# Second attention: the query's rotary add on VectorE through PSUM, the low half of a head's output by TensorE and ScalarE

## The diff under test

With `scan_beside`, VectorE computes the whole rotation of the queries: it writes the cosine part back into the PSUM bank of the projection, waits for its own results, and adds the sine part from there into `qr`. GpSimd adds only the keys. The low half of a head's output no longer comes from VectorE. TensorE multiplies the high half with the negative identity `negb` and accumulates it into the head's bank, and ScalarE copies what is left out, with the bias again. Both follow the high half's copy. `negb` moves to a place of the region that the attention leaves alone. Without a scan beside it the attention is as before.

```diff
+POOL_ROPE = (1,)
...
+            by_pool = POOL_ROPE if scan_beside else (0, 1)
+            by_dve = [w for w in range(2) if w not in by_pool]
...
                     def scores(h):
 
-                        pe.wait_ge(s_["rope_f"], 2 * (h + 1))
+                        if by_pool:
+                            pe.wait_ge(s_["rope_f"], len(by_pool) * (h + 1))
+                        for w in by_dve:
+                            pe.wait_ge(s_["a_free"], a_pos["qk", h, w] + 1)
...
+                    def subtract_hi(h):
+
+                        pe.wait_ge(s_["o_hi"], h + 1)
+                        nc.tensor.matmul(PS[:, 7], negb, op_at(h // G2)[:, 0, h % G2], start=False, stop=True,
+                                         skip_group_check=True).then_inc(s_["o_rest"], 1)
...
                                 project_qk(s + 1, 0 if wos else 1)
+                            if s >= 3 and scan_beside:
+                                subtract_hi(s - 3)
                             if turning:
                                 turn(s - 2, 2)
...
                             if 2 <= s < H2 + 2:
                                 turn_out(s - 2, 2)
+                            if s >= 3 and scan_beside:
+                                act.wait_ge(s_["o_rest"], h + 1)
+                                nc.scalar.activation(op_at(h // G2)[:, 1, h % G2], PS[:, 7], ACT.Identity,
+                                                     bias=col("bv2", h)).then_inc(s_["o_lo"], 1)
...
                         src = full_a()
-                        if s:
-                            dve.wait_ge(s_["rope_f"], 2 * (s - 1) + w + 1)
+                        if s and w in by_pool:
+                            dve.wait_ge(s_["rope_f"], len(by_pool) * (s - 1) + by_pool.index(w) + 1)
                         bias = col("bk2" if w else "bq2", s)
-                        nc.vector.scalar_tensor_tensor(rp[:, w], src, bias, ropet[:, 0], ALU.add,
-                                                       ALU.mult).then_inc(*own.one())
                         half = P // 2
+                        if w in by_pool:
+                            nc.vector.scalar_tensor_tensor(rp[:, w], src, bias, ropet[:, 0], ALU.add,
+                                                           ALU.mult).then_inc(*own.one())
                         for a, z in ((0, half), (half, 0)):
-                            sem = Af.one() if z == 0 else (s_["rope_in"], 1)
+                            sem = own.one() if w in by_dve else Af.one() if z == 0 else (s_["rope_in"], 1)
                             nc.vector.scalar_tensor_tensor(
                                 rother[w][a:a + half], halves(src)[z:z + half], bias[z:z + half],
                                 halves(ropet[:, 1])[z:z + half], ALU.add, ALU.mult).then_inc(*sem)
+                        if w in by_dve:
+                            dve.wait_ge(*own.now())
+                            nc.vector.scalar_tensor_tensor(src, src, bias, ropet[:, 0], ALU.add,
+                                                           ALU.mult).then_inc(*own.one())
+                            dve.wait_ge(*own.now())
+                            if s >= 2:
+                                dve.wait_ge(s_["b_full"], 2 * (s - 1))
+                            nc.vector.tensor_tensor(halves(qr[:, s % 2, w]), halves(src), rother[w],
+                                                    ALU.add).then_inc(*Af.one())
...
-                            if 3 <= s < STEPS - 1:
+                            if s >= 3 and not scan_beside:
                                 out_lo(s - 3)
                             for i in units:
                                 scan(i)
...
-                            if s == STEPS - 1:
-                                out_lo(s - 3)
```

More of the change, by code:

```diff
@@ L212 @@
 rope_lo nmax2 exp2 sum_inv p_norm o_hi o_lo router_in router_exp comb hm_hi hm_lo x_added dve_own
-pe_split pe_lo neg_ident act_own m_full g_free gelu y_free w_full w_free x2_out x2_in
+pe_split pe_lo neg_ident o_rest act_own m_full g_free gelu y_free w_full w_free x2_out x2_in
 """.split()
@@ L393, in scores_at @@
             return PS[:, 2, 0:P] if t == 0 else PS[:, 2, P:3 * P] if t == 1 else PS[:, 1 + t, 0:P * (t + 1)]
-        negb, _ = carve(at_on + 3 * S, [P], BF16)
+        negb, _ = carve(at_hm + KC * S + S, [P], BF16)
         def split_bank(n):
@@ L1650, in _ @@
                                 inputs(scans[s])
-                            for w in range(2 if s < H2 else 0):
-                                pool.wait_ge(s_["rope_in"], 2 * s + w + 1)
+                            for i, w in enumerate(by_pool if s < H2 else ()):
+                                pool.wait_ge(s_["rope_in"], len(by_pool) * s + i + 1)
                                 pool.wait_ge(s_["a_free"], a_pos["qk", s, w] + 1)
```

## What the kernel has to compute

```python
def _rotate_half(x):
    x1, x2 = jnp.split(x, 2, axis=-1)
    return jnp.concatenate((-x2, x1), axis=-1)
...
q = q * cos + _rotate_half(q) * sin
k = k * cos + _rotate_half(k) * sin
scores = jnp.einsum('bhqd,bhkd->bhqk', q, k) / math.sqrt(HD)
...
probs = jax.nn.softmax(scores.astype(jnp.float32), axis=-1).astype(q.dtype)
out = jnp.einsum('bhqk,bhkd->bhqd', probs, v)
out = out.transpose(0, 2, 1, 3).reshape(b, s, H * HD)
return out @ wo + bo
```

```python
state = state * dA + (d_t * u_t)[..., None] * B_t[:, None, :]
y_t = jnp.einsum('ben,bn->be', state, C_t)
```

## Where the time went without the edit

| | before |
|---|---|
| median of 3 runs | 2718.55 us (2712.76 to 2720.65) |
| profiled execution | 2718.42 us, its span 2716.6 us |
| TensorE matmul busy | 2243.1 us (83%) |
| VectorE busy | 1844.1 us (68%) |
| ScalarE busy | 1301.6 us (48%) |
| GpSimd busy | 1229.2 us (45%) |

### Profiler output for the unedited kernel

How to read it: one execution, slowest core, us unless ns; L and a number is a source line. 1 busy time by engine, 2 the same in 40 slices (tenths; PEclk the granted TensorE clock), 3 DMA queues, 4 the chain that set the end, 5 groups by cost and what they waited for, 6 DMA issues and landing times. The chain is left out here.

```text
span 2716.6 us, 28388 instructions
## 1 busy us (share of the span) xinstructions
PE 2243.1 (83%) x9928; PEld 1002.8 (37%) x9928; DVE 1844.1 (68%) x2565; ACT 1301.6 (48%) x2221; POOL 1229.2 (45%) x596
## 2 busy tenths in 40 slices
PE   3567566889978888889977888889978889799989
PEld 1221112445543223444543223444544223455544
DVE  5678885899964654898974663899974663644431
ACT  5455454565542554555542455555543355243431
POOL 2677871798831011598733011499753011211121
PEclk7777777899988899899987899899987999899989
DMA  5676422422223112322215102322215002211111
GB/s 200 176 219 215 159 71 59 147 82 94 90 56 79 44 30 65 133 81 90 93 41 97 40 12 82 112 88 89 89 44 118 32 13 82 83 58 62 62 59 62
DMA packets 74365, 238.47 MB, mean 88 GB/s; under 512 B 10912, under 2 KB 27808, under 8 KB 55024
## 3 DMA queue, kind: packets, MB, share of 16 engines
q1 hardware_dynamic: 48880, 152.76, 18.7%
q10 hardware_dynamic: 25344, 83.90, 9.5%
HBM read 190.35 MB, written 41.68 MB: 85 GB/s over the span
## 5 line engine op out<-in xcount | busy, mean ns | idle before, releaser
L2116 DVE TENSOR_REDUCE nm<-PS 128x1 f32<-128x512 f32 x512 | 333.3, 682 | 205.2 <-PE PS L1010 203.8
L1604 POOL TENSOR_TENSOR ys<-ys,region 128x1024 f32<-128x1024 f32 x128 | 340.7, 2662 | 109.3 <-DVE region L1825 109.3
L1615 POOL TENSOR_TENSOR region<-region 128x1024 f32<-128x1024 f32 x128 | 365.3, 2856 | 49.8 <-DMA region<-xd_d 20.3
L1498 ACT ACTIVATE region<-PS 128x1024 f32<-128x1024 f32 x256 | 258.1, 1022 | 239.5 <-PE PS L1021 234.8
L413 PE MATMUL PS<-ht,pair 128*128 128x512 bf16 x768 | 303.0, 394 | 77.9 <-ACT region L1295 23.4
L1657 POOL TENSOR_TENSOR region<-region 128x512 f32<-128x512 f32 x128 | 225.5, 1776 | 197.9 <-DVE region L1847 197.9
L1821 DVE TENSOR_TENSOR_SCAN region<-region 128x1024 f32<-128x1024 f32 x96 | 306.0, 3187 | 0.0
L415 PE MATMUL PS<-ht,pair 128*128 128x512 bf16 x768 | 302.6, 394 | 0.0
L414 PE MATMUL PS<-ht,pair 128*128 128x512 bf16 x768 | 302.4, 394 | 0.0
L1010 PE MATMUL PS<-region 96*128 96x512 bf16 x512 | 216.4, 430 | 85.0 <-DVE nm L2116 82.5
L1021 PE MATMUL PS<-region 99*128 99x512 bf16 x512 | 206.1, 423 | 38.8 <-ACT region L1498 37.0
(11 more groups left out here) (225 smaller groups left out, 4213.5 us busy)
## 6 DMA issues: line engine op xcount, KB each, us to landing
pair<-pair_d SPq DMA_DIRECT2D x96, 1024.0 KB, 5.2
region<-xd_d ACTq DMA_DIRECT2D x128, 256.0 KB, 3.4
pair<-chunks ACTq DMA_DIRECT2D x24, 1024.0 KB, 7.6
pair_d<-pair ACTq DMA_DIRECT2D x24, 1024.0 KB, 4.8
region<-stk_d SPq DMA_DIRECT2D x120, 128.0 KB, 5.8
stk_d<-region SPq DMA_DIRECT2D x20, 384.0 KB, 3.2
xt<-x SPq DMA_DIRECT2D x4, 1024.0 KB, 6.3
x_d<-xt SPq DMA_DIRECT2D x4, 1024.0 KB, 4.4
```

The lines of the kernel that those rows point to most:

```text
L1498: nc.scalar.activation(pt1[:, n % 2, q - 1:q + 1], src, ACT.Exp, scale=SCALE1).then_inc(*Bf.one())
L1604: nc.gpsimd.tensor_tensor(y, y, mem.bx[:, i % 2], ALU.add).then_inc(s_["y_acc"], 1)
L1615: nc.gpsimd.tensor_tensor(mem.bx[:, i % 2], mem.du[:, NE * u:NE * (u + 1)], mem.bb[:, s % 2].unsqueeze(1).to_broadcast([P, NE, S]), ALU.mu ...
L2116: nc.vector.tensor_reduce(nm1[:, c % 2, i:i + 1], src, AX.X, ALU.max, negate=True).then_inc(*Af.one())
```

## A guess before measuring

The prediction took VectorE to set the pace in the 48 attention steps beside the scan, with GpSimd as busy. VectorE's 12 us and the scans' 10 us made 2718.5 - 22 = 2697 us, range 2668 to 2728.

## On the chip

Faster: a run takes 1.2% less time than it did.

The kernel takes 2684.31 us (2680.24 to 2686.44) against 2715.9 us before (the median with a further run): a ratio of 0.988, with a 95% interval of 0.9863 to 0.9898, or 31.6 us less. The profiled execution took 2680.24 us, its span is 2678.4 us. It was the fastest of the four, so the profiles before and after lie further apart, 38.2 us, than the medians.

What follows compares the result with a forecast made beforehand.

Steps and rivals of the forecast that it cites:

- VectorE sets the pace, and its own work falls by 0.24 us a head, 12 us in all: Second attention beside the scan, 48 steps: VectorE bounds the step; 0.72 + 0.4 - 0.68 - 0.2 = 0.24 us a head less.
- the new add with its waits: VectorE, per head: an add with a PSUM operand, 0.68 us, plus two waits for its own results, 0.1 us each.
- The two waits for VectorE's own results: VectorE's rotation of the queries, per head: two added waits, estimated at 0.1 us each.
- the wait for ScalarE: VectorE's wait for ScalarE's high half would go: 6.1 us in 15 steps, about 0.4 us a step.
- The scans get back 0.2 us a step, 10 us in all: VectorE's scans beside the attention: of 1.6 us a step lost to GpSimd, 0.2 us returns, 10 us in all.
- The two halves add up: Over the 48 steps, VectorE's saved work, 12 us, and the scans' recovered time, 10 us, were summed to 22 us.
- TensorE's gains and losses were set against each other: Attention: earlier keys and queries against one more matmul a head and a queued wait for the high half; net zero.
- ScalarE's extra copy costs nothing that shows: Attention steps: ScalarE's added copy falls in time in which it waits, so no cost was counted.
- The way to the slower side: Second scan issued as GpSimd's add begins loses up to 1.6 us; half on 48 steps: near 2735 us; slower 0.17.

## Afterwards

### Why the prediction was right in its direction and short in its size

The forecast was 2697 us, 22 us less; the kernel takes 2684.31 us, 31.6 us less. The range held it, in part by luck: the larger of the two terms in the sum, 12 us, did not come, and 14.6 us came from the end of the attention, where the sum had no term. The main cause of the gain is that VectorE and GpSimd, which hold each other up, were both relieved, and that the end of each batch's attention became shorter. Of the 38.2 us between the two profiled executions, 13.8 lie in the first six steps of the three batches (288.0 to 274.2 us), 14.6 in the ends (96.9 to 82.3) and 6.5 in the steps between. With an unused add put on GpSimd in the changed kernel, the first six steps were back at 288.1 us and the whole at 2709.02. With the subtraction moved off VectorE and the rotation as before, the kernel took 2693.74 us, 23 us less than before, 16.2 of them in the ends. With only the last two heads' subtractions moved it took 2708.51, against 2716.31 before.

- **VectorE sets the pace, and its own work falls by 0.24 us a head, 12 us in all: this step failed.** In the first half of an attention, VectorE's work beside the scans went from 9.35 to 9.45 us a step. Without the subtraction the scan behind it starts 0.64 us sooner (0.72 forecast); the new add with its waits costs 0.74 us (0.88 forecast). The two waits for VectorE's own results, put at 0.1 us each with no row behind them, show as 0.03 to 0.04 us between instructions. What failed is the wait for ScalarE, taken as an average of 0.4 us a step: it isn't there in these steps. It stands in the later ones, where TensorE is full (60.00 of 60 us busy in one stretch after the change). There it is gone, but the wait for the exponentials rose from 2.8 to 6.1 us between 1140 and 1400 us. And VectorE doesn't set the pace of the first six steps alone: with the subtraction moved and the rotation as before they took 288.1 us, against 288.0 before.
- **The scans get back 0.2 us a step, 10 us in all: right in kind, half in size.** They got back 1.0 us a step in the first half, from 6.70 to 5.69 us, and 21.4 us over 96 scans, 19.4 of them in the first six steps. The mis-sized term was GpSimd's part in the pace. In these steps its queue had no idle time: before the change, 11.9 us of its own work (four adds of 2.35 us and two of 1.27) and 4.1 us more, nearly all of it held up by the scans, make the whole step of 16.05 us. With one add less the step is 15.14 us. The loss was also read too small: the scan of 2.54 us, taken as undisturbed, was itself held up by 0.28 us, as it takes 2.26 us alone.
- **The two halves add up: not in the first six steps.** Neither half alone moves them: 288.3 us with the rotation alone (VectorE rotates the queries, the low half is made as before), 288.1 with the subtraction alone, 288.0 before, 274.2 with both. With the subtraction alone the 0.64 us that VectorE's scan could start sooner came back within its scan (2.54 to 3.18 us), as GpSimd set the pace. With the rotation alone GpSimd was idle for 3.63 us in a step of 16.3 us, and VectorE's added work set it. That the two alone bring 6 and 23 us, nearly the 31.6 of both, is a coincidence of stages: the ends gain 6.1 and 16.2 us alone and 14.6 together.
- **TensorE's gains and losses were set against each other: about right over the kernel, and wrong at the end of the attention.** In the whole kernel TensorE waits 22.9 us for ScalarE's high halves ahead of the new matmul, 19.2 us less for GpSimd's rotation and 4.0 us less for the low half's reader to free a head's bank (12.0 before; 6.3 for ScalarE and 1.7 for VectorE after). For the end the sum had no term. There VectorE subtracted a low half, and waited for ScalarE to do so, before it took the statistics of the next batch's rows, 1.6 us in each batch. TensorE waited 5.23 us for these rows, transposed them at a granted clock of 0.50 and began the last projection at a clock that was 0.79 over its first 32 matmuls. After the change it waited 0.66 us, partly because its own matmuls ahead of the wait took 1.7 us longer at a clock of 0.58, and ran at 1.00 from there.
- **ScalarE's extra copy costs nothing that shows: held up in the steps.** ScalarE is busy 22 us more over the whole kernel, and 37.5 of 60 us in a stretch of the first half. At the end it costs 0.8 us a batch, as its copies stand ahead of the roots that the normalised rows need.
- **The way to the slower side, a second scan that starts behind GpSimd's add, did not come.** The scan is issued at 1169.85 us and GpSimd's add at 1169.92, 0.07 us behind it, so the scan takes its plain 2.26 us, and so in each of these steps: the add waits for the same VectorE instruction behind which the scan follows. With the rotation alone the subtraction stands between them. There the scan starts 0.56 us behind an add and takes 3.93 us: the danger was real.

What stays open: the 1.0 to 1.4 us that each end gained before its last two heads play a part, which came with a higher granted clock in the steps before (0.72 instead of 0.57 in the second batch). Also why the last projection began at a low clock before the change but not in the changed kernel with its last two heads as before, though TensorE had stood idle for 5.2 us in both. Also which wait the 6.5 us of the steps between come from, and why the rest of the span varies by some 6 us between kernels whose programs are almost the same there.

### What to carry to other kernels

When two engines are both nearly always busy, check whether they hold each other up within their instructions: the same instruction with two durations shows it. Then neither's busy time is its work, time taken from one of them can come back as a longer instruction on it, and relief for one alone can leave the step as it was. Moving work is to be costed stretch by stretch, with the last steps of a stage looked at on their own, since a small instruction in a long queue can stand there before what the next engine needs.

### What the runs showed that was not expected

- A saved instruction reappeared to the hundredth in the engine's own scan: 0.64 us less before it, 3.18 instead of 2.54 us in it, and the period stayed at 16.05 us.
- The first 32 matmuls of the same last projection took 8.50 us at a granted clock of 0.79 or 6.74 us at 1.00. An idle time ahead doesn't settle which. After 5.23 us idle, both the transposes (0.50) and the start of the projection were slow in the kernel before. After 5.24 us idle, with the last two heads of the full change put back as before, the transposes ran at 0.53 and the projection's matmuls at 0.38 us each, the full rate.
- An in-place VectorE instruction from and to PSUM took 0.76 us where the same one into SBUF took 0.74, and an add with one operand in PSUM took 0.69 us while GpSimd was in the middle of its own add: neither was held up.
